# A pre-norm transformer layer with quantized feed-forward: transposing DMAs that read SBUF in place of a DRAM copy

**Trace summary.** One profiled execution on the slowest core, in us unless ns is written; L12 is line 12 of the kernel. 1 busy time (PEld: TensorE's weight loads), 2 busy tenths in 40 slices (PEclk: granted clock), 3 DMA queues, 4 the chain that ended last, 5 costly groups with the idle time before them and its releaser, 6 DMA issues.

```text
span 2566.6 us, 35735 instructions; the slowest of 8 cores (2542.3 to 2566.6 us)
## 1 busy us (share of the span) xinstructions
PE 2291.0 (89%) x10658; PEld 912.8 (36%) x10658; DVE 1341.1 (52%) x2680; ACT 1477.0 (58%) x1462; POOL 154.8 (6%) x279
## 2 busy tenths in 40 slices
PE   0598987888898679999999999999999879999997
PEld 0243322222233234444443433333333334444443
DVE  3465654767743688886433532333333566555531
ACT  1328987777788433333340199999999643333331
POOL 1000000000000012111011000000000001111000
PEclk9799998888999889999999999999999989999999
DMA  8715554655523676776676010111103377555543
GB/s 201 188 35 167 156 150 115 168 159 165 156 63 79 201 193 192 214 201 165 147 154 153 9 22 18 22 26 26 22 18 71 110 216 175 148 148 153 135 126 96
DMA packets 310457, 318.60 MB, mean 124 GB/s; under 512 B 228304, under 2 KB 249088, under 8 KB 305920
## 3 DMA queue, kind: packets, MB, share of 16 engines
q1 hardware_dynamic: 278944, 214.61, 32.5%
q0 software_dynamic: 30656, 100.30, 13.8%
q10 hardware_dynamic: 672, 1.40, 0.2%
HBM read 188.61 MB, written 93.83 MB: 110 GB/s over the span
## 4 chain that ended last, share of the span: by engine, by line
PE 66%; DMA 13%; DVE 8%; issue 4%; SPq 3%; ACT 3%; DVEq 3%; ACTq 0%; POOL 0%; POOLq 0%
PE PS L745 16%; PE PS L761 15%; PE PS L691 8%; PE PS L631 7%; PE PS L726 7%; PE PS L720 5%; PE PS L652 4%; PE PS L671 3%; DMA wch<-w1t_in 3%; ACT ew L815 2%; DMA rec_dram<-rec 2%; DMA wch<-w2t_in 2%; DVE w1o L1016 2%; DMA recB<-rec_dram 1%; SPq L370 1%
## 5 line engine op out<-in xcount | busy, mean ns | idle before, releaser
L815 ACT ACTIVATE ew<-PS,shiftc 128x1024 bf16<-128x1024 f32 x1024 | 1096.8, 1117 | 241.3 <-PE PS L691 239.4
L761 PE MATMUL PS<-w1q,xqT 128*128 128x512 fp8e4 x2048 | 456.8, 384 | 46.5 <-DMA xqT<-xq_dram 31.2
L745 PE MATMUL PS<-w2q,hqT 128*128 128x512 fp8e4 x2048 | 448.1, 380 | 5.2 <-DMA hqT<-hq_dram 5.2
L726 PE MATMUL PS<-ew,vt 128*65 128x512 bf16 (+3 forms) x1280 | 369.9, 367 | 77.5 <-DVE oTu L959 43.8
L691 PE MATMUL PS<-qT,kT 64*128 64x512 bf16 x2048 | 406.0, 392 | 31.5 <-ACT ew L815 28.9
L825 ACT ACTIVATE h<-PS,zeroc,sxc 128x512 bf16<-128x512 f32 x256 | 197.6, 777 | 390.3 <-PE PS L761 389.9
L631 PE MATMUL PS<-ln1T,wqk 128*128 128x512 bf16 x1024 | 381.8, 393 | 3.1 <-DVE vd L943 3.1
L720 PE MATMUL PS<-ew,vd 128*65 128x512 bf16 (+3 forms) x1152 | 324.2, 346 | 6.6 <-DVE ew L1081 6.5
L761 PEld LDWEIGHTS PS<-w1q,xqT 128*128 128x128 bf16 x2048 | 202.0, 99 | 296.2 <-issue 61.7
L745 PEld LDWEIGHTS PS<-w2q,hqT 128*128 128x128 bf16 x2048 | 200.7, 98 | 248.1 <-issue 7.6
L833 ACT ACTIVATE hm<-h,magicc,hs 128x1024 f32<-128x1024 bf16 x128 | 148.5, 1231 | 210.5 <-DVEq L1134 210.5
(11 more groups left out here) (102 smaller groups left out, 1157.7 us busy)
## 6 DMA issues: line engine op xcount, KB each, us to landing
wch<-w1t_in SPq DMA_DIRECT2D x64, 512.0 KB, 4.0
wch<-w2t_in SPq DMA_DIRECT2D x64, 512.0 KB, 4.1
hq_dram<-h SPq DMA_DIRECT2D x32, 1024.0 KB, 4.6
recB<-rec_dram SPq DMA_DIRECT2D x64, 256.0 KB, 3.8
xo<-x_in POOLq DMA_DIRECT2D x32, 512.0 KB, 5.5
x_dram<-xo POOLq DMA_DIRECT2D x32, 512.0 KB, 3.2
xr<-x_dram POOLq DMA_DIRECT2D x64, 256.0 KB, 4.0
y_out<-xr POOLq DMA_DIRECT2D x64, 256.0 KB, 6.4
```

Of the source, the lines that this page charges most:

```text
L726: mm = T.matmul(bank[4 + a][0:VW, left:512], vt[:, kt, VW * hd:VW * (hd + 1)], ew[u % NEW][:, a, left:512], start=(kt == 0), stop=(kt == N ...
L745: mm = T.matmul(bank[4 + e], hqT[n % 2][:, j, :], w2q[:, j, 512 * e:512 * (e + 1)], start=(j == 0), stop=(j == 31))
L761: mm = T.matmul(bank[hg % 4], xqT[:, dc, 128 * t:128 * (t + 1)], w1q[:, hg, dc, :], start=(dc == 0), stop=(dc == 7))
L815: S.activation(out=ew[i % NEW].rearrange("p a c -> p (a c)"), in_=PS[:, 1024 * (i % 2):1024 * (i % 2 + 1)], func=AF.Exp, bias=shiftc, scal ...
```

**Timings so far.**

| | before |
|---|---|
| time, median of 3 runs | 2566.45 us |
| profiled execution: its time / span of its slowest core | 2568.13 us / 2566.6 us |
| TensorE (PE) busy | 2291.0 us (89%) |
| VectorE (DVE) / ScalarE (ACT) busy | 1341.1 us (52%) / 1477.0 us (58%) |
| queue q1 (DMAs issued by SyncE): packets, MB, share of 16 engines | 278944, 214.61, 32.5% |
| HBM read / written | 188.61 MB / 93.83 MB |
| TensorE waits for `xqT`, 865 to 2190 us | 31.2 us, 3 times |
| TensorE waits for `hqT`, 865 to 2190 us | 5.2 us, once |

**Computes.**

```
x = x + attention(layernorm(x))      # 16 x 2048 x 1024, 16 heads of 64, relative position bias
x = x + ffn(layernorm(x))
def quant_act(x):                    # per row
    scale = 127.0 / clip(max(abs(x), axis=-1), EPS, None)
    return clip(round(x * scale), -128, 127) / scale
def ffn(x):                          # w1: 4096 x 1024, w2: 1024 x 4096, quantized to -1, 0, 1 times a scale
    h = gelu(quant_act(x) @ quant_weight(w1).T)
    return quant_act(h) @ quant_weight(w2).T
```

**Modification.** The blocks `xq_dram` and `hq_dram`, their stores and the semaphores of these are given up. The transposing DMAs read `xq`, `xq_early` and `h` in SBUF. Who overwrites such a tile waits for the landing of its transpose. The first two transposes into `hqT` wait until the early blocks have been read, since they share bytes.

```diff
@@ -380,12 +376,8 @@
                     def turn_xq(t):
                         n = NT * b + t
                         SP.wait_ge(xq_made, n + 1)
-                        SP.dma_start(out=xq_dram[rows(b, t), :],
-                                     in_=(xq_early if t < EARLY else xq)[n % 2]
-                                     ).then_inc(xq_stored[n % 2], 16)
-                        SP.wait_ge(xq_stored[n % 2], 16 * (n // 2 + 1))
                         SP.dma_start_transpose(xqT[:, :, 128 * t:128 * (t + 1)],
-                                               xq_dram[rows(b, t), :]
+                                               (xq_early if t < EARLY else xq)[n % 2]
                                                ).then_inc(xqT_loaded[n % 2], 16)
 
                     def load_w1(hg):
@@ -471,12 +463,12 @@
                     for t in range(NT):
                         n = NT * b + t
                         SP.wait_ge(f1_quant, 4 * (n + 1))
-                        SP.dma_start(out=hq_dram[rows(b, t), :], in_=h[n % 2]
-                                     ).then_inc(hq_stored[n % 2], 16)
-                        SP.wait_ge(hq_stored[n % 2], 16 * (n // 2 + 1))
                         if t >= 2:
                             SP.wait_ge(f2_mm, 2 * (n - 1))
-                        SP.dma_start_transpose(hqT[n % 2], hq_dram[rows(b, t), :]
+                        else:
+                            for s in range(2):
+                                SP.wait_ge(xqT_loaded[s], 16 * ((NT * b + EARLY) // 2))
+                        SP.dma_start_transpose(hqT[n % 2], h[n % 2]
                                                ).then_inc(hqT_loaded[n % 2], 16)
                         if t + EARLY < NT:
                             turn_xq(t + EARLY)
@@ -821,7 +813,7 @@
                         for hg in range(8):
                             S.wait_ge(f1_mm, 8 * n + hg + 1)
                             if hg == 0 and n >= 2:
-                                S.wait_ge(hq_stored[n % 2], 16 * (n // 2))
+                                S.wait_ge(hqT_loaded[n % 2], 16 * (n // 2))
                             S.activation(out=h[n % 2][:, 512 * hg:512 * (hg + 1)],
                                          in_=bank[hg % 4], func=AF.Gelu, bias=zeroc,
                                          scale=sxc[:, n:n + 1]).then_inc(f1_gelu, 1)
@@ -1057,7 +1049,7 @@
                         V.drain()
                         yield
                         if n >= 2:
-                            V.wait_ge(xq_stored[n % 2], 16 * (n // 2))
+                            V.wait_ge(xqT_loaded[n % 2], 16 * (n // 2))
                         V.tensor_scalar(out=qt, in0=zt, scalar1=-MAGIC, scalar2=None,
                                         op0=ALU.add).then_inc(xq_made, 1)
 
```

More of the change, by code:

```diff
@@ L160, in build_nc @@
     x1_dram = dram("x1_dram", [TOK, D], F32)
-    xq_dram = dram("xq_dram", [TOK, D], BF16)
-    hq_dram = dram("hq_dram", [TOK, HID], BF16)
     es = contextlib.ExitStack()
@@ L321, in build_nc @@
         xq_made = sem("xq_made")
-        xq_stored = [sem(f"xq_stored{i}") for i in range(2)]
         xqT_loaded = [sem(f"xqT_loaded{i}") for i in range(2)]
@@ L328, in build_nc @@
         f1_quant = sem("f1_quant")
-        hq_stored = [sem(f"hq_stored{i}") for i in range(2)]
         hqT_loaded = [sem(f"hqT_loaded{i}") for i in range(2)]
```

**Effect.** The kernel needs nearly the same time, 0.37% less.

The changed kernel takes 0.9963 of the time before (95% interval 0.9948 to 0.9978): 0.37%, or about 9.5 us of 2566 us (5.6 to 13.3). Its median is 2560.9 us (20 runs) and that of the kernel before, run again beside it, 2571.44 us (20 runs; the medians hold runs with a die at a lower granted clock, the ratio leaves these out).

What follows compares the result with a forecast made beforehand. The prediction took TensorE to bound the kernel, with only the two feed-forward heads able to move. Loss from VectorE's wait and gain from less traffic summed to -3 to +1 us, giving 2565.0 us, range 2555.0 to 2580.0 us.

Steps and rivals of the forecast that it cites:

- giving the stores up buys nothing in the long feed-forward stretches: Long stretches of both feed-forward stages: TensorE is busy throughout, stores and transposes lie hidden behind matmuls, so no gain.
- only the two heads can move: Only the heads of the two feed-forward stages, where TensorE waits, can change; sum -3 to +1 us.
- VectorE waits for the transpose in place of the store, 0.5 us worse at each head: Both heads: VectorE waits for the transpose, 4.5 us median, instead of the store, 4.0 us; about 1 us worse in all.
- less traffic around the broadcast of the reciprocals gives 1 or 2 us back at each head: Both heads: less traffic around the broadcast of the reciprocals may give back 1 or 2 us at each.
- The way to the slower side, transposes that read SBUF landing far later: Both heads: transposes take say 20 us, not 4.5; VectorE waits 15 us more; about 2596 us; over 1% slower 0.14.

**Why the prediction was right in its verdict and short in its sum.**

The forecast was 2565.0 us, a gain of 1.4 us out of a sum of -3 to +1 us, with a range of 2555.0 to 2580.0 us; measured were 2560.9 us and a gain of 0.37%, about 9.5 us. The verdict, within 1%, held. The sum did not: no term of it reaches below -3 us, and the lower end of the range, 2555.0 us, came from none, so that it covered the measured time is partly luck.

The main cause of the gain is that SyncE no longer waits for a store ahead of two transposes: that of the first early tile, at the end of attention in both sequences (7.7 and 8.4 us from store to transpose in the mean of the cores), and that of the last hidden tile of the first sequence (10.3 us). In the traces of the two kernels the time from the last exp of attention to the first second product is 2.02 and 2.29 us shorter, and the stretch with the last hidden tile 2.84 us: 7.1 us of the 9.5. In versions with plain DMAs in place of the transposing ones, giving up the DRAM copy everywhere brought the time to 0.9915 of the kernel before; with the copy put back at these two tiles alone it was 0.997, with the copy at all 32 tiles 0.9974.

- **That giving the stores up buys nothing in the long feed-forward stretches**: right inside them (TensorE busy 340.00 of 340.00 us and 441.00 of 441.00 us again, with a DMA share that fell by 0.12), wrong at the end of the first. The step that failed is that a window up to 1290 us was taken for the whole stage, which goes on to 1390 us. The last hidden tile has no first product of a later tile behind it, and beside its store run the loads of the value weights for the next sequence: on core 0 its transpose went out 10.48 us after its store, TensorE waited 5.50 us, and its matmuls behind that ran at a granted clock of 0.83. The 5.2 us of idle time before the second products in the page of before, ended by `hqT`, was this wait (5.23 us at 1374 us on that core); the forecast, for which TensorE waits in the two heads only, has no term for it.
- **That only the two heads can move**: the step left out what stands ahead of a head. No term of the sum was for early tile 0, for whose store SyncE waited 8.95 us on core 0, with loads that the head needs behind it in its queue. TensorE stood still there too (3.51 us on core 0, not at all on the slowest core in the first sequence), but that did not decide: in a version with plain DMAs and all stores put back behind the moves its first matmul came 1.72 and 0.52 us sooner than with the stores ahead, and the head ended 0.2 us sooner and 0.3 us later.
- **That VectorE waits for the transpose in place of the store, 0.5 us worse at each head**: right that the one wait takes the place of the other, 4.11 us for the store and 4.04 us for the transpose in the second head. The 0.5 us of loss was not there, for a transpose of an early tile lands in 3.6 us, not in the 4.5 us of before.
- **That less traffic around the broadcast of the reciprocals gives 1 or 2 us back at each head**: the size is right, the reason is not. From the move of the denominators to the landing of that broadcast it took 28.13 and 27.70 us and takes 25.98 and 25.83 us. But in the version with plain DMAs in which only the two tiles went through DRAM again and 94% of the stores stayed away, it took 29.13 and 28.59 us, no less than with all the stores (27.92 and 27.47 us). It hangs on the copy of early tile 0, not on the amount of traffic, so this term was right by luck.
- **The way to the slower side, transposes that read SBUF landing far later**: it didn't happen. Those of a hidden tile land in 9.0 us (9.5 before).

Of the 9.5 us the traces show 7.1 us, inside the interval of 5.6 to 13.3 us; whether the rest is more than scatter is open. So is what the stores' traffic costs once nobody waits for them: in the versions with plain DMAs, stores put back behind the moves took 6.5 of 10.5 us back (standard error 2.7).

**What to carry to other kernels.**

Where a chain of copies lies behind compute in the steady state, look at the first and the last tile of each stage by themselves: the first has no work ahead that hides it, the last none behind, and there each landing that is given up is worth its wait (2 to 3 us at each such place here, of stores that took 8 to 10 us, since other waits end not much sooner). An engine that issues DMAs in order and waits for one holds up all that stand behind it: follow that queue, and not only the engine that stands idle. Read a wait in the page with its time of day before it is put into a chain, and let windows reach to the end of the stage. Less traffic was worth nothing that could be measured as long as the two waits were kept: with 39.3 of 41.9 MB gone the time was that of all the stores. With the waits gone, the same stores did cost time.

**What the runs showed of the hardware.**

A transposing DMA landed about as soon from SBUF as from DRAM here. The 128x4096 bf16 block (1 MB) lands in 9.0 us from SBUF and in 9.5 us from DRAM in the median, the 128x1024 block in 3.6 to 3.9 us and in 4.5 us. The issue of the larger one by SyncE, core 7, in the view of the tile (duration in ns, min/median/max), after:

```profile
L471 SPq DMA_TRANSPOSE hqT<-h x32: 4874/4986/9297, 903.9 to 2518.0; - x32
```

and before:

```profile
L479 SPq DMA_TRANSPOSE hqT<-hq_dram x32: 5007/5990/8076, 915.3 to 2525.9; - x32
```

So a transpose of such a block holds the queue that issues it for 5 to 6 us, while the store of the same block held it for 0.34 us.

A small DMA pays for what stands ahead of it: the 4 KB store of the reciprocals lands in 1.4 us in the median of all 64, but in 9.8 to 9.9 us in the mean of the cores where it follows the four 1 MB loads of `w2q` in SyncE's queue (before), in 9.6 us after.

The Trainium skill ("Advanced Engine Details and Errata", section "X-Bar Transpose (TRN2)") says that transposing DMAs there are as fast as regular ones. For this block the traces agree or not by what is called regular: the plain store of the same 1 MB to DRAM landed in 4.6 us, but the plain DMAs that move it to the same tile in pieces of 256 B took 8.2 us from the first issue to the last landing (median of 32, core 7), against 9.0 us.
